# Moving the preparation of a four-part graph network into its first layer, and joining two products of its dense chain

## The chip, the core and the metric

The kernel is one program on one core of a Trainium2 chip. The metric is the device time in microseconds (us) of one execution; three runs of the kernel before gave 14,432.24, 14,436.55 and 14,463.47 us, median 14,436.55. One further execution was recorded by the profiler. The engines are PE (matrix products; PEld is its loading of the stationary operand), DVE (vector), ACT (scalar), POOL (issues the indirect DMAs here, and some additions) and SP (only issues DMAs). A small q behind an engine's name (SPq) is its queue of instructions.

## What is computed

Four graph networks stand one behind the other on N = 100,000 nodes of 128 features and E = 50,000 edges, sorted by destination. After each, its output is added to its input and every row is normalized:

```python
x = layernorm(x + L0(x))   # 3 SAGE layers, each with batch norm over all nodes and relu
x = layernorm(x + L1(x))   # one layer: x @ W_self.T + mean(neighbours) @ W_neigh.T, relu
x = layernorm(x + L2(x))   # one attention layer: softmax of q.k over the edges of a node
x = layernorm(x + L3(x))   # 5 GAT layers, with a skip to x0 in the middle three:
#   c = gat(h); h = 0.8*c + 0.2*x0; h = (1-beta)*h + beta*(h @ mid_w); h = leaky_relu(h)
```

A GAT layer makes h = x @ W and two scores per node, h @ a_src and h @ a_dst. The score of an edge is leaky_relu of both with a term of its 16 attributes, (edge_attr @ We) @ a_edge. A self loop is added to every node, with the mean of its edges' attributes. A node without edges sees only its self loop, whose softmax is 1, so for it a GAT layer is the dense product alone.

## The kernel before, in words

It is a row of stages with a barrier between them (`nc.Block`): preparation in three blocks, three SAGE layers (`sage_layer`) each with its `batch_norm`, `skip_pass`, `dense_chain`, and then the stages over the edges. Only the head and the dense chain matter here.

**Preparation.** Block 1: SP loads the edge lists (`src_i`, `dst_i`, `dpad`), the edge attributes (`ea`, 127 partitions of 392 x 16 numbers and one short row), the boundary columns and the vectors for the attribute term. DVE makes masks from them (where a run of equal destinations ends, slots, counts), then for each of five GAT layers the attribute term of all edges: a product over 128x6272 (L335), a reduction (L336), a scan. Block 2: SP loads all weights, PE and DVE turn, scale and combine them. Block 3: more turned copies for the chain, after the PSUM buffers `ps` have given way to `bank` (four banks) and `pair` (two of two banks).

**SAGE layer 0.** Each engine runs a list of beats written out by hand. In each beat, up to two groups of 512 nodes go through the dense product; from beat 8 on, each beat also takes b, four columns of edges (512 edges). 98 such b are gathered in 14 groups of seven. POOL issues two gathers per column, one for sources (L659) and one for destinations (L664), at most two groups ahead of DVE.

**Batch norm of layer 0.** SP loads the finished edge rows into one of two buffers of 28 columns, POOL scatters them column by column (L1135), and SP reloads a buffer once all its 28 scatters have landed. The other engines compute the norm's factors; ACT does one root.

**The dense chain.** 196 groups q of 512 nodes go through all dense products from the mean layer to the last GAT layer in a software pipeline. In slot n each engine works on several groups at different depths, in an order written out by hand. For GAT layer 0: `layer_0` makes x0 (transposed) in bank 1, ACT writes it to `x0t` with the bias (`bias_0`, L1691); `scores_0` makes the two scores into the top of pair 0 (L1598), ACT copies them into `y2` (L1697); one slot later `rows(q, 0)` makes rows and the scores of layer 1 by a product of x0t with `turn_w` (identity and two columns, 130 wide, L1644) into pair 0, and ACT copies these to `rows_o` (L1711). Pair 0 is also used by `rows(q, 2)`, pair 1 by layers 1 and 3. The wait of `rows(q, 0)` reads:

```python
pe.wait_ge(d_x0.h, d_x0.at(q + 1))
pe.wait_ge(d_scr.h, d_scr.at(min(q + 2, NGD)))
```

DVE does the leaky relu (`leak`, L1773), the residuals (L1800), the statistics of three normalizations (`stats`, `aggregate`, `add_eps` L1818, `invert`, `shift` L1827); ACT the root (L1716), the copies out of PSUM and the scalings (`scale`, L1728). The order of ACT in a slot is: lift MEAN, root, x0t, score copy, rows 0, lift ATT, wt 1 (L1704), scale MEAN, wt 2, lift OUT, scale ATT, rows 2, wt 3, scale OUT.

Of the kernel before, what the change touches and what calls it, by code (L numbers as in the profile page):

```python
# [27 lines left out]
P = 128  # L28
D = 128
# [45 lines left out]
def gnn(nc, t, out):  # L75
# [19 lines left out]
    ctx, front, early = ExitStack(), ExitStack(), ExitStack()  # L95
    with ctx, nc.allow_non_contiguous_dma(reason="single columns of weights and of edge lists"):
# [5 lines left out]

        def tmp(name, shape, dt=F32):
            return early.enter_context(nc.sbuf_tensor(name, shape, dt))
# [62 lines left out]
        back_m = sb("back_m", [P, P])  # L167
        fixo = sb("fixo", [P, D])
# [11 lines left out]
        zrow = tmp("zrow", [P, COLS])  # L180
        dstf = tmp("dstf", [P, COLS])
        slot_i = tmp("slot_i", [P, COLS + 1], I32)
        sl_all = tmp("sl_all", [P, COLS])
        dpad = tmp("dpad", [P, COLS], I32)
        ea = tmp("ea", [P, COLS * ED])
        eat = tmp("eat", [P, COLS * ED])
        vrow = tmp("vrow", [P, LAYERS * ED])
        e4 = tmp("e4", [P, LAYERS])
        raw_w = tmp("raw_w", [P, 11, D])
        qw = tmp("qw", [P, D + 1])[:, :]  # L190
        gat_raw = tmp("gat_raw", [P, LAYERS, D])
        mixed = tmp("mixed", [P, 3, D])
        spread = tmp("spread", [P, 4 + LAYERS, D])
        vec = tmp("vec", [P, 24])

        ps = [early.enter_context(nc.psum_tensor(f"ps{i}", [P, 512], F32)) for i in range(8)]
# [18 lines left out]
        NLOAD = [0]  # L215
        with nc.Block() as block:
            def edge_load(sp, dst_ap, dram, s, w=1):

                n = 0
                src_v = dram[0:ROWS * COLS] if w == 1 else dram[0:ROWS * COLS, :]  # L220
                pat = "(p j) -> p j" if w == 1 else "(p j) k -> p (j k)"
                sp.dma_start(dst_ap[0:ROWS, 0:COLS * w], src_v.rearrange(pat, p=ROWS)).then_inc(s.h, 16)
                n += 16
                if REST:
                    src_v = dram[ROWS * COLS:E] if w == 1 else dram[ROWS * COLS:E, :]
                    sp.dma_start(dst_ap[ROWS:ROWS + 1, 0:REST * w], src_v.rearrange(pat, p=1)).then_inc(s.h, 16)
                    n += 16
                return n

            bnd = fx[:, 0:2].bitcast(I32)  # L230

            @block.sync
            def _(sp):

                sp.wait_ge(d2a.h, d2a.at(1))
                sp.wait_ge(pool_s.h, pool_s.at(1))
                n = edge_load(sp, src_i, t["src"], load)
                n += edge_load(sp, dst_i, t["dst"], load)
                n += edge_load(sp, dpad, t["dst"], load)
                n += edge_load(sp, ea, t["edge_attr_16"], load, ED)  # L240
                dd = t["dst"].rearrange("(e o) -> e o", o=1)
                sp.dma_start(bnd[1:LIVE, 0:1], dd[COLS - 1:COLS - 1 + (LIVE - 2) * COLS + 1:COLS, :]).then_inc(load.h, 16)
                sp.dma_start(bnd[0:LIVE - 1, 1:2], dd[COLS:COLS + (LIVE - 2) * COLS + 1:COLS, :]).then_inc(load.h, 16)
                n += 32

                for l in range(LAYERS):
                    sp.dma_start(eat[0:ED, l * D:(l + 1) * D], t["L3_gnn_Wes"][l]).then_inc(load.h, 16)
                    for k in range(ED):
                        sp.dma_start(eat[k:k + 1, (LAYERS + l) * D:(LAYERS + l + 1) * D],
                                     t["L3_gnn_a_edges"][l:l + 1, :]).then_inc(load.h, 16)  # L250
                    n += 16 + 16 * ED
                NLOAD[0] = n
                sp.wait_ge(load.h, load.at(n))

                sp.sem_inc(a2d.h, 1)

            @block.gpsimd
            def _(pool):
                pool.iota(slot_i[:, :], [[1, COLS + 1]], base=N, channel_multiplier=COLP)
                pool.memset(ea[:, :], 0.0)  # L260
                pool.memset(ident[:, :], 0.0).then_inc(pool_s.h, 1)
                pool.wait_ge(pool_s.h, pool_s.at(1))
                pool.affine_select(out=ident[:, :], in_=ident[:, :], compare_op=ALU.not_equal, fill=1.0, base=0,
                                   pattern=[[-1, P]], channel_multiplier=1).then_inc(pool_s.h, 1)

                pool.wait_ge(d2p.h, d2p.at(2))
                pool.affine_select(out=chain_m[:, :], in_=chain_m[:, :], compare_op=ALU.is_gt, fill=0.0, base=0,
                                   pattern=[[1, P]], channel_multiplier=-1).then_inc(pool_s.h, 1)
                pool.affine_select(out=chain_pen[:, :], in_=chain_pen[:, :], compare_op=ALU.is_gt, fill=0.0, base=0,
                                   pattern=[[-1, P]], channel_multiplier=1).then_inc(pool_s.h, 1)  # L270
# [97 lines left out]
        p2d.base += 2  # L368
        load.base += NLOAD[0]

# [2637 lines left out]
```

## Time and profile before

| | us |
|---|---|
| three runs, median | 14,436.55 |
| profiled execution, own time | 14,421.56 |
| its span, first to last instruction | 14,419.7 |
| PE, DVE, ACT, POOL busy | 9,249; 8,937; 6,667; 7,108 |
| preparation, up to the first gather | 329.8 |
| SAGE layer 0, up to its barrier | 1,525 |
| its batch norm, last scatter begins | 2,041.6 |
| dense chain, first to last of its slots | 5,290 to 8,440 |

Times inside the execution are counted from the first instruction. The busy shares are averages over stages with different limits, so each stage has to be read by itself. A row of the timeline that stands for several like instructions has their count at its end (x8); what stands in brackets is the idle time of the engine ahead of it and what ended it, as inferred from the events of semaphores.

### The profile page before, as it was taken

The page shows a single profiled execution, that of the slowest core. Times are in us where ns is not written, and L with a number is a line of the kernel's source. Part 1 is how long each engine was busy: PE and PEld are TensorE (multiplying, and loading weights), DVE is VectorE, ACT ScalarE, POOL GpSimd, SP SyncE. Part 2 cuts the span into 40 slices and gives each one's busy share as a digit, 9 for nine tenths or more (in the row PEclk, how much of TensorE's full clock was granted, in tenths as well). Part 3 has the DMA queues.
Part 4 walks back from the last instruction along what each step waited for, and adds up shares of the span by engine and source line. Part 5 has one row for each costly group of instructions (what it writes and reads, how often), then busy time and mean ns, then how long its engine had stood idle before and what let it go on. Part 6 is the DMA issues. An engine that isn't in the chain of part 4 may idle for free. (4 is left out here: it accounts for less than half of the span.)

```text
span 14419.7 us, 187861 instructions
## 1 busy us (share of the span) xinstructions
PE 9249.4 (64%) x50850; PEld 7047.3 (49%) x50850; DVE 8937.1 (62%) x29335; ACT 6666.9 (46%) x15824; POOL 7108.4 (49%) x6482
## 2 busy tenths in 40 slices
PE   0566116666667779999999967746655465655840
PEld 0565116666665557777777755524433343333420
DVE  3788128877885556666666644435547687877940
ACT  0444015544545656666666644424435454444333
POOL 1777576646650012222222233347637676676757
PEclk9899558878779999999999988878778888888765
DMA  1555235545447863333333333323326565555642
GB/s 37 179 189 178 79 110 164 163 135 166 162 150 224 262 199 133 134 136 132 135 135 134 130 108 106 100 75 97 92 70 191 166 183 149 164 168 149 182 120 82
DMA packets 1073925, 2043.01 MB, mean 142 GB/s; under 512 B 179270, under 2 KB 338342, under 8 KB 1069182
## 3 DMA queue, kind: packets, MB, share of 16 engines
q1 hardware_dynamic: 897214, 1684.01, 35.1%
q0 software_dynamic: 175680, 347.00, 9.9%
q8 instruction: 434, 7.11, 0.2%
q14 instruction: 597, 4.89, 0.1%
HBM read 1063.76 MB, written 982.31 MB: 142 GB/s over the span
## 5 line engine op out<-in xcount | busy, mean ns | idle before, releaser
L2511 POOL DMA_INDIRECT grows<-gat_tab,new_i x1568 | 1701.7, 1085 | 827.8 <-issue 503.4
L1773 DVE SCALAR_TENSOR_TENSOR hl<-wt 128x512 f32<-128x512 f32 x588 | 524.7, 892 | 1143.8 <-ACT wt L1704 1143.8
L1526 POOL TENSOR_TENSOR res<-y,norm_rows 128x512 f32<-128x512 f32 x196 | 248.7, 1269 | 1996.9 <-ACT y L1728 1996.9
L2016 POOL DMA_INDIRECT grows<-tab_y,new_i x784 | 761.4, 971 | 863.2 <-DVEq L2310 470.0
L2611 PE MATMUL pair<-turn_w,h_b 128*128 128x130 f32 x3144 | 504.5, 309 | 651.5 <-DVE h_b L2790 579.7
L749 PE MATMUL bank<-sage_r,s_ht 128*128 128x128 f32 x4704 | 689.9, 293 | 298.6 <-DVE s_out L1020 133.8
L638 POOL TENSOR_TENSOR acc_p<-acc_p,s_out 128x512 f32<-128x512 f32 x392 | 592.6, 1512 | 524.1 <-DVE s_out L1024 518.5
L759 PE MATMUL bank<-ident,s_y 128*128 128x128 f32 x1179 | 269.6, 369 | 885.7 <-ACT s_y L846 884.2
L1728 ACT ACTIVATE y<-uo,mvs 128x128 f32<-128x128 f32 x1568 | 646.6, 485 | 409.1 <-DVE mvs L1827 409.1
L825 ACT ACTIVATE s_ht<-bank,bn_col 128x512 f32<-128x512 f32 x392 | 304.6, 777 | 1136.7 <-PE bank L741 1134.5
L1526 POOL TENSOR_TENSOR res<-yin,norm_rows 128x512 f32<-128x512 f32 x196 | 332.8, 1699 | 995.0 <-DMA yin<-tab_y 992.4
L749 PEld LDWEIGHTS bank<-sage_r,s_ht 128*128 128x128 f32 x4704 | 620.2, 205 | 365.8 <-issue 298.1
L2329 DVE BATCH_NORM_STATS2 st6e<-pair 128x6 f32<-128x128 f32 x786 | 175.4, 286 | 998.2 <-PE pair L2100 998.2
L2611 PEld LDWEIGHTS pair<-turn_w,h_b 128*128 128x128 f32 x3144 | 433.7, 213 | 728.0 <-DVE h_b L2790 635.4
L741 PE MATMUL bank<-ident,s_xin 128*128 128x128 f32 x2352 | 443.6, 322 | 531.0 <-DMA s_xin<-sage_tab 523.7
L2773 DVE SCALAR_TENSOR_TENSOR y_b<-st_b,sc_all,hsa 128x128 f32<-128x128 f32 x1960 | 675.9, 345 | 124.9 <-ACT hsa L2644 124.7
L1644 PEld LDWEIGHTS pair<-turn_w,hl 128*128 128x128 f32 x4704 | 609.7, 192 | 212.8 <-issue 211.8
L846 ACT ACTIVATE s_y<-s_state,inv_cnt 128x128 f32<-128x128 f32 x1176 | 375.7, 390 | 723.0 <-DVE s_state L946 723.0
L2761 DVE SCALAR_TENSOR_TENSOR st_b<-st_b,x_all,grows 128x128 f32<-128x128 f32 x1960 | 676.9, 345 | 17.6
L2779 DVE SCALAR_TENSOR_TENSOR fixv<-st_b,fixm,fixv 128x128 f32<-128x128 f32 x1960 | 671.9, 343 | 0.0
L2575 PE MATMUL bank<-ident,y_b 128*128 128x128 f32 x1965 | 342.4, 302 | 511.0 <-DVE y_b L2773 498.4
L2575 PEld LDWEIGHTS bank<-ident,y_b 128*128 128x128 f32 x1965 | 268.3, 157 | 779.8 <-DVE y_b L2773 587.9
(485 smaller groups left out, 31405.8 us busy)
## 6 DMA issues: line engine op xcount, KB each, us to landing
gat_tab<-rows_o SPq DMA_DIRECT2D x776, 260.0 KB, 2.6
gat_tab<-eo SPq DMA_DIRECT2D x392, 260.0 KB, 2.8
spare<-gat_tab SPq DMA_DIRECT2D x392, 260.0 KB
sage_tab<-s_out SPq DMA_DIRECT2D x388, 256.0 KB
spare<-own_x SPq DMA_DIRECT2D x294, 256.0 KB, 2.7
zin<-sage_tab SPq DMA_DIRECT2D x146, 512.0 KB, 4.6
tab_y<-sk_yo SPq DMA_DIRECT2D x146, 512.0 KB, 7.3
tab_y<-y SPq DMA_DIRECT2D x194, 260.0 KB, 2.3
```

What stands on the lines that cost most here:

```text
L638: pool.tensor_tensor(acc_p[0:m], acc_p[0:m], outd[0:m, q % DR, :, 0:D], ALU.add).then_inc(d_summed.h, 1)
L749: mm = pe.matmul(O_D[:, j * D:(j + 1) * D], s_ht[:, q % 2, j * D:(j + 1) * D], wr, start=True, stop=True)
L1526: pool.tensor_tensor(res[k][:, q % RES[k]], a, bc(b, GT), ALU.add).then_inc(d_res[k].h, 1)
L1644: mm = pe.matmul(o[:, at:at + W], a[:, k * D:(k + 1) * D], turn_w[:, l, :], start=True, stop=True)
L1728: ins = act.activation(o[:, q % 3, j, 0:D], uo[k][:, q % 2, j, :], ACT.Identity, bias=mvs[:, n % 2, k, j, 0:1], scale=mvs[:, n % 2, k, j, ...
L2016: pool.indirect_dma_start(out=arow[:, c % ring, :], out_offset=None, in_=src_tab[:, :], in_offset=bass.IndirectOffsetOnAxis(ap=new_i[:, c: ...
L2511: pool.indirect_dma_start(out=grows[:, c % ring, :], out_offset=None, in_=tab[:, :], in_offset=bass.IndirectOffsetOnAxis(ap=new_i[:, c:c + ...
L2575: mm = pe.transpose(bank[b % 2][:, j * D:(j + 1) * D], y_b[:, b % 3, j, :], ident[:, :])
L2611: mm = pe.matmul(pair[0][:, at:at + W], h_b[:, b % 4, j * D:(j + 1) * D], turn_w[:, L, :], start=True, stop=True)
L2761: done["c", c] = go.mark(dve.scalar_tensor_tensor(st_b[:, b % 4, j, :], before, x_all[:, 0, c:c + 1], grows[:, c % ring, 0:D], ALU.mult, A ...
L2773: ins = dve.scalar_tensor_tensor(y_b[:, b % 3, j, :], s, sc_all[:, c:c + 1], hsa[:, b % 3, j, :], ALU.mult, ALU.add)
L2779: done["f"] = go.mark(dve.scalar_tensor_tensor(fixv[:, :], s, fixm[:, c:c + 1], fixv[:, :], ALU.mult, ALU.add))
```

## The change

Blocks 1 and 2 of the preparation are taken apart. Loads of the edge lists and the masks go into the SAGE layer 0 block, each engine's part ahead of or between its beats. The edge attributes, all weights but the first layer's, and everything computed from them go into the block of the first batch norm, where ACT issues the loads. Block 3 goes ahead of the dense chain and also makes two joined operands. In the chain, `scores_0` and `rows(q, 0)` become one set of four products of 132 columns in slot n-7, with a weight that holds W, W times the scores of layer 1, and the scores of layer 0; DVE takes the result out of PSUM and adds the bias, in place of two copies on ACT.

In the cut diff below, `index_loads` goes on with the two boundary columns (on `ld_dst`) and the two weights of layer 0 (`ld_w`); `late_loads` waits until DVE has cleared `ea`, and goes on with 124 small loads (85 for the attribute term, 18 of 128x128, 21 of one column); `late_consts` stands behind DVE's part of the norm and ends with what block 2 computed, at the same sizes. The blocks shown are, in order: the new helpers, POOL, SP, PE and DVE of SAGE layer 0, ACT of the batch norm, its two new functions, and PE, ACT and DVE of the dense chain.

```diff
+        def index_loads(sp):
+            sp.wait_ge(d2a.h, d2a.at(1))
+            edge_load(sp, src_i, t["src"], ld_idx)
+            edge_load(sp, dst_i, t["dst"], ld_idx)
+            edge_load(sp, dpad, t["dst"], ld_dst)
+...
+        def chain_masks(pool):
+            pool.wait_ge(d2p.h, d2p.at(2))
+            pool.affine_select(out=chain_m[:, :], ...).then_inc(pool_s.h, 1)
+            pool.affine_select(out=chain_pen[:, :], ...).then_inc(pool_s.h, 1)
+        def chain_count(pe):
+            pe.wait_ge(pool_s.h, pool_s.at(3))
+            pe.matmul(T_B[:, 0:1], chain_m[:, :], lrow[:, 0:1], ...).then_inc(p2d.h, 1)
 ...
+                    if first:
+                        index_consts(pool)
+                        pool.wait_ge(ld_idx.h, ld_idx.at(IDX))
...
+                        if first and b == CB:
+                            chain_masks(pool)
...
+                    if first:
+                        index_loads(sp)
...
+                        if first and n == 20:
+                            norm_loads(sp)
...
+                        if first and n == 2:
+                            chain_turn(pe)
+                        if first and n == 6:
+                            chain_count(pe)
...
+                    if first:
+                        index_masks(dve, go)
...
+                        if first and n == 4:
+                            chain_equal(dve, go)
+                        if first and n == 7:
+                            chain_counts(dve, go)
...
                 def _(act):
-                    act.wait_ge(d2a.h, d2a.at(1))
+                    if l == 0:
+                        late_loads(act)
+                    act.wait_ge(d2a.h, d2a.at(1 + (l == 0)))
                     act.activation(sums[:, 4:5], sums[:, 2:3], ACT.Sqrt).then_inc(a2d.h, 1)
+        def late_loads(act):
+            act.wait_ge(d2a.h, d2a.at(1))
+            n = edge_load(act, ea, t["edge_attr_16"], load, ED)
...
+        def late_consts(dve, go):
+            dve.wait_ge(load.h, load.at(NLOAD[0]))
...
+            for l in range(LAYERS):
+                for h in range(4):
+                    go(dve.tensor_tensor(part, ea3[:, h * QC:(h + 1) * QC, :], v, ALU.mult))
+                    go(dve.tensor_reduce(edge_c[:, l, h * QC:(h + 1) * QC], part, AX, ALU.add))
...
...
-                    def scores_0(q):
+                    def rows_0(q):
+                        pe.wait_ge(d_ht[OUT].h, d_ht[OUT].at(q + 1))
                         if q >= 1:
+                            pe.wait_ge(d_row[0].h, d_row[0].at(q))
                             pe.wait_ge(d_scr.h, d_scr.at(q))
-                        if q >= 2:
-                            pe.wait_ge(d_row[0].h, d_row[0].at(q - 1))
                         if q >= 4:
                             pe.wait_ge(d_row[2].h, d_row[2].at(q - 3))
-                        for j in range(GT):
-                            mm = pe.matmul(pair[0][:, 2 * W + 2 * j:2 * W + 2 * j + 2], yt[2][:, q % 2, j * D:(j + 1) * D],
-                                           gat_s[:, 0, :], start=True, stop=True)
-                        mm.then_inc(d_sc.h, 1)
+                        for k in range(GT):
+                            at = k // 2 * GT * D + k % 2 * (W + 2)
+                            mm = pe.matmul(pair[0][:, at:at + W + 2], yt[2][:, q % 2, k * D:(k + 1) * D], cat_w[:, :],
+                                           start=True, stop=True)
+                        mm.then_inc(d_nm[0].h, 1)
...
+                        if l == 2:
+                            pe.wait_ge(d_row[0].h, d_row[0].at(min(q + 4, NGD)))
+                            pe.wait_ge(d_scr.h, d_scr.at(min(q + 4, NGD)))
...
-                        if has(n - 8):
-                            rows(n - 8, 0)
...
-                            scores_0(n - 7)
-                        if has(n - 8):
-                            lift_rows(n - 8, 0)
...
+                    def take_0(q):
+                        dve.wait_ge(d_nm[0].h, d_nm[0].at(q + 1))
...
+                        for b in range(2):
+                            ins = dve.tensor_tensor(rows_o[0][:, q % 3, 2 * b:2 * b + 2, :], v[:, b, :, 0:W], bc(cat_b[:, :], 2),
+                                                    ALU.add)
+                        ins.then_inc(d_row[0].h, 1)
+                        dve.tensor_copy(y2[:, q % 3, :, D:W].rearrange("p (b j) s -> p b j s", b=2), v[:, :, :, W:W + 2])\
+                           .then_inc(d_scr.h, 1)
...
                             residual(n - 1, MEAN)
+                        if has(n - 7):
+                            take_0(n - 7)
                         if n >= 2:
                             invert(n - 1)
```

## Rows read from the trace of the kernel before

**Rows 1.** The windows view, two stretches: length, busy us per engine, TensorE clock, DMA share, GB/s.
```profile
200.00:300.00 100.00, 0.59 (x2) 0.50 (x2) 77.78 (x41) 0.00 (x0) 5.75 (x1) 1.00 0.06 13
6500.00:7000.00 500.00, 457.56 (x2804) 355.71 (x2803) 317.96 (x1149) 315.35 (x731) 130.82 (x95) 0.97 0.37 136
```

**Rows 2.** The timeline of the DMA queue SP at the start (start us, us, line, out<-in).
```profile
9.38 0.35 SPq L222 DMA_DIRECT2D src_i<-in_src_dram  x1
...
12.69 7.93 SPq L226 DMA_DIRECT2D dst_i<-in_dst_dram  x1
```

**Rows 3.** The DMA view from 9 to 160 us.
```profile
DMA packets 832, 3.82 MB, mean 25 GB/s; under 512 B 292, under 2 KB 704, under 8 KB 704
...
q1 hardware_dynamic: 832, 3.82, 6.2%
...
ea<-in_edge_attr_dram SPq DMA_DIRECT2D x1, 3111.5 KB
```

**Rows 4.** The timeline of DVE: first mask instruction, and first of the third block.
```profile
182.06 0.17 DVE L286 CAST fx<-fx 128x2 f32<-128x2 int32 x1 [172.76 <-SPq L255]
...
326.48 0.23 DVE L524 COPY turn_w<-ident 128x128 f32<-128x128 f32 x1 [0.53 <-PEq L382]
```

**Rows 5.** The source view of one of the two gathers of layer 0, L659 (ns min/median/max, first and last start).
```profile
L659 POOL DMA_INDIRECT s_rows<-in_x_dram,src_i x392: 940/947/2026, 329.8 to 1428.2; - x196
```

**Rows 6.** The waits view from 329 to 1525 us (us in total, times, longest).
```profile
DVE s_out L1020 <- DMA s_rows<-in_x_dram,src_i: 73.9, 12, 8.7
...
DVE own_fix L915 <- DMA s_own<-in_x_dram,dst_i: 26.9, 1, 26.9
```

**Rows 7.** The source view of the scatter, L1135 (as rows 5).
```profile
L1135 POOL DMA_INDIRECT sage_tab<-s_rows,scat_i x392: 980/982/1023, 1532.6 to 2040.3; - x196
```

**Rows 8.** The timeline of DVE and POOL at 199 us.
```profile
198.85 6.74 DVE L335 TENSOR_TENSOR eat<-ea,vrow 128x6272 f32<-128x6272 f32 x1
199.01 6.74 POOL L269 TENSOR_SCALAR_AFFINE_SELECT chain_pen<-chain_pen 128x128 f32<-128x128 f32 x1
```

**Rows 9.** The source view of L1526, one instruction per slot of the chain.
```profile
L1526 POOL TENSOR_TENSOR res<-yin,norm_rows x196: 1260/1719/1732, 5290.1 to 8281.8; 128x512 f32<-128x512 f32 x196
```

**Rows 10.** The timeline of ACT in one slot.
```profile
6516.25 0.69 ACT L1704 ACTIVATE wt<-bank,bias_c 128x512 f32<-128x512 f32 x1
...
6520.72 0.21 ACT L1716 ACTIVATE sds<-mvs 128x12 f32<-128x12 f32 x1 [1.77 <-DVE mvs L1818]
6520.83 0.67 ACT L1691 ACTIVATE x0t<-bank,bias_c 128x512 f32<-128x512 f32 x1
6521.40 0.16 ACT L1697 COPY y<-pair 128x8 f32<-128x8 f32 x1
...
6524.12 0.69 ACT L1704 ACTIVATE wt<-bank,bias_c 128x512 f32<-128x512 f32 x1 [0.22 <-PE bank L1608]
6526.94 1.65 ACT L1728 ACTIVATE y<-uo,mvs 128x128 f32<-128x128 f32 x4 [2.12 <-DVE mvs L1827]
```

**Rows 11.** The timeline of PE in the same slot.
```profile
6518.26 0.95 PE L1598 MATMUL pair<-gat_s,yt 128*128 128x2 f32 x8
6519.30 1.13 PE L1577 MATMUL bank<-mean_w,yt 128*128 128x128 f32 x8
6521.66 1.13 PE L1644 MATMUL pair<-turn_w,x0t 128*128 128x130 f32 x8 [1.23 <-ACT x0t L1691]
```

**Rows 12.** The timeline of DVE in the same slot.
```profile
6516.97 0.71 DVE L1773 SCALAR_TENSOR_TENSOR hl<-wt 128x512 f32<-128x512 f32 x1 [0.73 <-ACT wt L1704]
...
6520.51 0.17 DVE L1818 TENSOR_SCALAR mvs<-mvs 128x12 f32<-128x12 f32 x1
6520.59 0.69 DVE L1787 TENSOR_TENSOR uo<-bank,norm_rows 128x512 f32<-128x512 f32 x1
6524.84 0.69 DVE L1773 SCALAR_TENSOR_TENSOR hl<-wt 128x512 f32<-128x512 f32 x1 [3.56 <-ACT wt L1704]
```

**Rows 13.** The timeline of DVE: the addition of 128 columns out of PSUM.
```profile
1518.78 0.29 DVE L1071 TENSOR_TENSOR fixt<-bank,fixv 128x128 f32<-128x128 f32 x1 [0.95 <-PE bank L815]
```

More of the change, by code:

```diff
@@ L569, in gnn @@
         pos_f = sg("pos_f", [P, CN])
+        zrow = sg("zrow", [P, COLS])
+        dstf = sg("dstf", [P, COLS])
+        slot_i = sg("slot_i", [P, COLS + 1], I32)
+        sl_all = sg("sl_all", [P, COLS])
+        dpad = sg("dpad", [P, COLS], I32)
+        bnd = fx[:, 0:2].bitcast(I32)
+        T_A, T_B = pair[1][:, 0:GT * D], pair[1][:, GT * D:2 * GT * D]
+        ps = [*(b[:, :] for b in bank), pair[0][:, 0:GT * D], pair[0][:, GT * D:2 * GT * D], T_A, T_B]
+        ld_idx, ld_dst, ld_w = sem("ld_idx"), sem("ld_dst"), sem("ld_w")
         x_in = [sem(f"x_in{k}") for k in range(XIN)]
@@ new lines, in norm_loads, with index_consts @@
+        def norm_loads(sp):
+            for l in range(3):
+                for k, name in enumerate(("L0_gnn_b", "L0_gnn_gamma", "L0_gnn_beta")):
+                    sp.dma_start(bn_par[:, k, l:l + 1], t[name][l].rearrange("(p o) -> p o", o=1)).then_inc(load.h, 16)
+        def index_consts(pool):
+            pool.iota(slot_i[:, :], [[1, COLS + 1]], base=N, channel_multiplier=COLP)
+            pool.memset(ident[:, :], 0.0).then_inc(pool_s.h, 1)
+            pool.wait_ge(pool_s.h, pool_s.at(1))
+            pool.affine_select(out=ident[:, :], in_=ident[:, :], compare_op=ALU.not_equal, fill=1.0, base=0,
+                               pattern=[[-1, P]], channel_multiplier=1).then_inc(pool_s.h, 1)
@@ L638, in total_d @@
                         pool.tensor_tensor(acc_p[0:m], acc_p[0:m], outd[0:m, q % DR, :, 0:D], ALU.add).then_inc(d_summed.h, 1)
-                    if not first:
+                    if first:
+                        index_consts(pool)
+                        pool.wait_ge(ld_idx.h, ld_idx.at(IDX))
+                    else:
                         pool.wait_ge(n_zero.h, n_zero.at(1))
@@ L722, in _ @@
                     if first:
+                        sp.wait_ge(load.h, load.at(16 * 9))
                         sp.wait_ge(fix_own.h, fix_own.at(1))
@@ new lines, in gnn @@
+        vec, qw, vrow, e4 = flat_z[:, 0:24], flat_z[:, 128:128 + D + 1], flat_z[:, 384:384 + LAYERS * ED], flat_z[:, 512:512 + LAYERS]
+        assert 4 * QC == COLS and COLS * ED <= RING * D and 2 * LAYERS * D + QC * ED <= XIN * UN * (D + 1)
+        raw = [raw_w[:, i, :] for i in range(8)]
+        mean_ws, mean_wn, att_ww, att_ws, kw, mids = raw[0], raw[1], raw[2], raw[3], raw[4], raw[5:8]
+        gat_raw_t = [gat_raw[:, l, :] for l in range(LAYERS)]
+        mbeta = [mixed[:, l, :] for l in range(3)]
@@ L1692, in bias_0 @@
                            .then_inc(d_x0.h, 1)
-                    def scores_0(q):
-                        act.wait_ge(d_sc.h, d_sc.at(q + 1))
-                        act.copy(y2[:, q % 3, :, D:W], pair[0][:, 2 * W:2 * W + 2 * GT].rearrange("p (j s) -> p j s", s=2))\
-                           .then_inc(d_scr.h, 1)
                     def bias(q, l):
```

589 lines of the change are left out of this document (280 added, 309 removed).

## The prediction, made before the change was run

> **What bounds the kernel now.** I read the windows view first, then the timeline of each stretch that the diff touches, then the waits. The kernel is a row of stages with a barrier between them, so each edit is priced in its own stage. The preparation ahead of layer 0 computes nothing of the graph: from 200 to 300 us PE is busy 0.6 us and DVE 78 [rows 1]. The first gather of layer 0 starts only at 329.8, and the two kinds follow one another 1.40 us apart, (1428.2 - 329.8)/(2 x 391) [rows 5]. From there POOL sets the pace of layer 0: DVE waited for gathered rows in 12 of its 14 groups of seven beats, 6.2 us each time [rows 6], so DVE has that much to spare per group. In the batch norm behind layer 0, POOL issues 392 scatters from 1532.6 to 2040.3, one per 1.298 us [rows 7]; the other engines are idle there after some 10 us. The dense chain runs one slot per (8281.8 - 5290.1)/195 = 15.34 us [rows 9].
>
> What bounds that slot decides the size of the second gain. PE looks like the bound: busy 457.6 of 500 us, clock 0.97 [rows 1]. But it stands still 1.23 us each slot ahead of L1644 [rows 11]. The profile names x0t as the releaser, at 6521.50; the code says that rows(n-8, 0) reads the x0t of the slot before, and that the wait that ends last is d_scr, the small score copy of ACT that ends at 6521.56 [rows 10]. So the slot is a closed ring over ACT and DVE, and PE fits into it. Follow it from leak 3 on DVE at 6516.97 to add_eps at 6520.51 [rows 12]; ACT's root at 6520.72, x0t, score copy, then a wait for PE's rows 0, their copy, the lift of ATT, and wt of layer 1 at 6524.12 [rows 10]; leak 1 at 6524.84 [rows 12]; scale MEAN at 6526.94 [rows 10], which runs without a pause to wt of layer 3 and the next leak 3.
>
> **The change, part by part.** First, the start. SP's first load now waits for five memsets only, at about 2.6 us instead of 9.38, as two memsets of 5.3 us are gone from ahead of it. The POOL gathers need only src and dst. Before, the fourth load of these was released at 12.69 + 7.93 = 20.62, which is 11.2 us after the first [rows 2], and one list lasts about 8 us (three lists and ea, 3.82 MB at 25 GB/s, one after another [rows 3]). So both lists are there at 2.6 + 11.2 + 8 = 22, and the gathers start at about 23. That is 329.8 - 23 = 307 us earlier. Bounds: if dpad, the boundary columns and the wait behind them count too, 45 us and a gain of 285; no case for over 312.
>
> What could take the place of that wait: DVE's masks need dpad (about 30 us) and last some 12 us from the instruction that stood at 182.06 [rows 4], so to about 42, and the memsets of the layer to 47. The first beat with edges needs the first 56 gathers, 56 x 1.40 = 78 us after the first of them, at 101. Before, DVE had done its eight dense beats 26.9 us ahead of that point [rows 6], in some 49 us, and now it starts 20 to 24 us later against POOL: at least 3 us to spare. But PE's beat 6 now waits for POOL's first affine_select, queued behind those 56 gathers; behind it stand two dense beats, 11 us, and DVE's beat 8. DVE enters the edges some 8 to 11 us late. It has 6.2 us per group to spare, so POOL, two groups ahead, never notices: nothing. Without that cover it would cost 11.
>
> The third block (326.5 to 329.8 [rows 4, 5]) is moved ahead of the chain, with a second round trip over PE and seven more copies: 3.3 + 2.5, say 6 us there; bounds 4 and 10.
>
> Second, the batch norm. ACT issues ea and 124 small loads, then its root; DVE then does what lay in the preparation, under 110 us of work. ACT's issue is held while ea moves, as SP's was: about 130 us, then 124 issues at the 0.4 us of SP's [rows 2]: 180 us, root, and DVE until about 290 us after the start of the stage. The scatters last 508 us [rows 7]: hidden by 200 us. What is not hidden is what both share. (a) The ea load has 127 partitions, and with it on the queue the 16 DMA engines are busy 6.2%, one in sixteen [rows 3]: one engine carries 3111.5 KB for about 127 us at 25 GB/s. A scatter spreads over all engines, and SP may reload a group's slots only when all its 28 scatters have landed. If that engine served nothing else, group 0 would land after 127 us, while POOL has issued two groups after 2 x 28 x 1.298 = 73 us: a stall of 54 us. If it shares without harm, 0. I take 25, the middle, as half of its turns should go to the scatters. (b) DVE's TENSOR_TENSOR over SBUF holds POOL: an affine_select begun at 199.01 ended with the 6.74 us product of DVE [rows 8]. The 20 quarter products last 5 x 6.74 = 34 us; a scatter in progress needs the port for part of its time, so 10 of bounds 0 and 34. Together +35, bounds 0 and 88.
>
> Third, the chain. Removed from PE: the score products, 0.95 us (6518.26), and rows 0, an equal set moved up to that place with 132 columns for 130. Product MEAN at 6519.30 stays [rows 11]; it also waits for DVE's residual. ACT loses the score copy, the wait for PE, and the copy of rows 0: from root to wt of layer 1 took 6524.12 - 6520.72 = 3.40 us [rows 10]. Left are the root's 0.11, x0t 0.57, and the lift of ATT 0.5: 1.18. So the ring loses 2.2 us. PE must have layer 1's product by 6521.9: product MEAN 6519.30 + 0.97, turn 0.43, product 1.06 = 21.76; it just holds. Added on DVE, between residual MEAN and the reciprocal and so in the ring: two additions of 260 columns out of PSUM and a copy of 8. 512 columns take 0.69 [rows 12], 128 take 0.29 [rows 13]: 0.29 + 132 x 1.04 ns = 0.43 each, with the overlap of 0.09 seen between neighbours 0.34; twice, and 0.09 for the copy: 0.77. Bounds 0.60 (one pass over 520 columns) and 1.2 (no overlap). Net 2.20 - 0.77 = 1.43 us per slot, to about 13.9; 196 slots carry it: 280 us. Bounds 1.0 and 1.6 per slot: 196 and 314. PE's own work is 15.34 - 1.35 idle - 0.95 = 13.0, so it does not bind yet, and its turn at pair 0 (rows 2 behind take_0) comes a good 1 us after take_0 ends.
>
> **Sum.** Own time of the profiled execution 14,421.6; -307 + 6 + 35 - 280 = -546: 13,876. The median of the three runs lies 15 us above the profiled one, so 13,890.
>
> **The rivals.** (A) As forecast, within the bounds of each term: 0.62, 13,820 to 13,960. (B) The chain gives little: PE at 13.0 of 13.9 us has three tenants in pair 0, and take_0 stands behind leak 1 and a residual on DVE; if rows 2 has to wait 1.8 us for it, PE's 13.0 becomes 14.8 and the slot saves 0.5, 98 us: 14,070. For it: PE is already 92% busy [rows 1]. Against: the order above. 0.13. (C) The scatter stage is hit with the full 88 us: 13,943. For it: one engine, whole group awaited; against: the scatters fill little of it. 0.13. (D) The chain gives more, as DVE's two waits in the ring also shrink, or the start hides more: 13,800. 0.07. (E) The preparation is late in its new place, ACT's loads going on past 508 us: 200 us of margin must go; each microsecond more costs one; 14,000 at 300 us over expectation. 0.03. (F) Slower: PE's clock falls in the chain because PE now waits for the ring in each slot. At clock 0.97 its work is 13.0 us; the start gains 266 net, so the slot must grow by 1.36 to 16.7, which needs a mean clock of 0.97 x 13.0/16.7 = 0.75. Against: PE will be busy 13.0 of 13.9, denser than now. 0.02, 14,690 at a clock of 0.70, where the slot is 18.0.
>
> The Trainium skill, "TensorE: Matmul & The Clock Gate", section "What's actually happening", says that the slow clock is the default and activity lifts it. The trace agrees so far that the dense chain has 0.97.
>
> **How the numbers follow.** The time is A's. The range of 8 in 10 goes from 13,800, D, to 14,030, which leaves out B and F and half of E. A change under 0.2%, 29 us, can't be told from none. Faster has A to E: 0.97; same 0.01, for mishaps that cancel; slower 0.02.
>
> **What would show it.** First gather at 23 us; layer 0 as long as before (about 1195 us from first gather to barrier); the scatters from first to last 508 + 35 us, with POOL waiting once or twice for s_rows while ea lands; DVE done long before them; slots of the chain 13.9 us apart, no wait ahead of wt of layer 1, scale MEAN 0.8 us further behind leak 1 than now. The prediction is wrong if layer 0 gets longer by what the start gave, if scatter gaps go on after ea has landed, or if PE waits in the chain are gone while slots stay above 14.8.

## The result, and the profile after

| | before | after | after, second series |
|---|---|---|---|
| median of four (us) | 14,444.5 | 13,806.5 (13,791 to 13,815) | 13,759.2 (13,750 to 13,766) |
| ratio to before, with its 95% interval | 1 | 0.9556 [0.954, 0.9573] | 0.9542 [0.9526, 0.9558] |
| span of the profiled execution | 14,419.7 | 13,806.0 | 13,747.4 |

The forecast was 13,890, range 13,800 to 14,030, chance of faster 0.97. The change is faster, and the time lies in the range, near its lower end; the second series (where before gave 14,420) is 41 us below it. Stage by stage, in the profiled executions of the first series:

| stage | before | after | difference | forecast |
|---|---|---|---|---|
| start to first gather | 329.8 | 20.9 | -308.9 | -307 |
| first gather of layer 0 to first scatter | 1,202.8 | 1,196.6 | -6.2 | 0 |
| first to last scatter | 507.7 | 557.3 | +49.6 | +35 |
| last scatter to the start of the chain, with the third block | 3,249.8 | 3,252.8 | +3.0 | +6 |
| start of the chain to the first gather behind it | 3,163.0 | 2,754.4 | -408.6 | -280 |
| the rest | 5,966.6 | 6,024.0 | +57.4 | 0 |

The head is read first, in the kernel after. POOL's timeline at the start:

```profile
20.86 1.12 POOL L470 DMA_INDIRECT s_rows<-in_x_dram,src_i  x1 [18.89 <-DMA dst_i<-in_dst_dram]
```

The waits of layer 0 in it (as rows 6), where DVE waits for gathered rows and PE for POOL's mask:

```profile
DVE s_out L843 <- DMA s_rows<-in_x_dram,src_i: 49.3, 11, 5.3
...
PE pair L327 <- POOL chain_m L313: 15.8, 1, 15.8
```

POOL's wait for reloaded slots in the batch norm:

```profile
POOL sage_tab L1122 <- DMA s_rows<-sage_tab: 130.9, 3, 101.1
```

The source view of the scatter, now L1122 (as rows 7):

```profile
L1122 POOL DMA_INDIRECT sage_tab<-s_rows,scat_i x392: 980/982/2062, 1217.5 to 1774.8; - x196
```

ACT's issues in that stage, up to its root, and POOL's row behind its longest new stall:

```profile
1216.76 0.51 ACTq L273 DMA_DIRECT2D s_own<-in_edge_attr_dram  x1
...
1217.71 65.96 ACTq L974 DMA_DIRECT2D s_xin<-in_L_gnn_Wes_dram  x1
...
1318.75 35.64 ACTq L974 DMA_DIRECT2D s_xin<-in_L_gnn_a_edges_dram  x16
...
1394.25 0.20 ACT L1139 ACTIVATE sums<-sums 128x1 f32<-128x1 f32 x1
```
```profile
1354.84 0.98 POOL L1122 DMA_INDIRECT sage_tab<-s_rows,scat_i  x1 [24.49 <-DMA s_rows<-sage_tab]
```

The first gather is 309 us earlier [rows 2, 5]. Of POOL's three waits for s_rows one is the start of the stage (101.1); the two others, 5.3 and 24.5 us, are new, and the second ends at 1354.84, just when ACT's issues run freely again: small loads are held from 1217.71 to 1354.41 behind the edge attributes. The largest scatter is 2,062 ns for 1,023 [rows 7]. ACT's root comes 178 us after the stage's start, DVE is done at 1,511.9, 295 us after the start (forecast about 290) and 263 us ahead of the last scatter: hidden, as forecast.

The chain, as rows 9 and 10 to 12: L1567 once per slot, then one slot of ACT, DVE and PE in the kernel after.

```profile
L1567 POOL TENSOR_TENSOR res<-yin,norm_rows x196: 1262/1718/1729, 5027.6 to 7636.3; 128x512 f32<-128x512 f32 x196
```
```profile
6507.44 0.21 ACT L1747 ACTIVATE sds<-mvs 128x12 f32<-128x12 f32 x1 [1.78 <-DVE mvs L1860]
...
6508.59 0.70 ACT L1735 ACTIVATE wt<-bank,bias_c 128x512 f32<-128x512 f32 x1
6512.16 1.65 ACT L1759 ACTIVATE y<-uo,mvs 128x128 f32<-128x128 f32 x4 [2.87 <-DVE mvs L1869]
```
```profile
6509.32 0.69 DVE L1801 SCALAR_TENSOR_TENSOR hl<-wt 128x512 f32<-128x512 f32 x1 [1.33 <-ACT wt L1735]
6509.93 0.69 DVE L1842 TENSOR_TENSOR uo<-uo,res 128x512 f32<-128x512 f32 x1
6510.53 0.76 DVE L1818 TENSOR_TENSOR rows_o<-pair,cat_b 128x260 f32<-128x260 f32 x2
6511.21 0.16 DVE L1821 COPY y<-pair 128x8 f32<-128x8 f32 x1
6511.28 0.22 DVE L1865 RECIPROCAL mvs<-sds 128x12 f32<-128x12 f32 x1
```
```profile
6504.11 1.06 PE L1640 MATMUL pair<-cat_w,yt 128*128 128x132 f32 x8
6506.02 1.13 PE L1618 MATMUL bank<-mean_w,yt 128*128 128x128 f32 x8 [0.84 <-DVE uo L1842]
```

Root to wt of layer 1 is 1.15 us for 3.40 [rows 10] (forecast 1.18), and take_0 holds the ring for 6511.28 - 6510.53 = 0.75 (forecast 0.77). From one root of ACT to the next the slot is 13.81 us (6507.44, and 6521.25 in the slot behind), forecast 13.9.

So why did the chain give 409 us and not 280? In the kernel before the slots weren't all alike. Two successive roots of ACT (L1716) in it stand at 6403.56 and 6420.54: 16.98 us. By this row of each slot, 118 slots last 15.30 us and 71 are longer, nearly all of 16.97, in runs of 8 or 9 with 13 to 15 short ones between. The windows view of one long slot of the kernel before, cut at PE's pause, then what PE did behind it (columns as rows 1 and rows 11):

```profile
6403.30:6404.50 1.20, 0.00 (x0) 0.02 (x1) 0.80 (x3) 0.85 (x3) 0.00 (x0) 1.00 0.28 104
6404.50:6407.50 3.00, 2.99 (x13) 2.97 (x14) 0.00 (x0) 0.71 (x2) 0.00 (x0) 0.52 0.00 0
6407.50:6408.60 1.10, 1.10 (x4) 0.37 (x3) 0.00 (x0) 0.47 (x1) 0.00 (x0) 0.76 0.00 0
6408.60:6420.20 11.60, 11.51 (x75) 8.87 (x73) 9.13 (x34) 7.99 (x18) 4.12 (x3) 1.00 0.39 147
```
```profile
6404.51 1.98 PE L1644 MATMUL pair<-turn_w,x0t 128*128 128x130 f32 x8 [1.23 <-ACT x0t L1691]
6406.28 1.06 PE L1558 MATMUL bank<-ident,y 128*128 128x128 f32 x4
6407.14 1.47 PE L1608 MATMUL bank<-x0t,both_w 128*128 128x512 f32 x2
```

Right behind PE's pause the granted clock is 0.52, the lower of its two levels (1.2 for 2.4 GHz), for about three microseconds. Rows 0 takes 1.98 us for 1.13 [rows 11], the turn 1.06 for 0.60, layer 1's product 1.47 for 1.02, and all three stand in the ring, so the slot grows by 1.67. Over the chain the long slots cost 114 us. The mean clock of 0.97 [rows 1] hides that. A window of two milliseconds inside the chain, of before and of after:

```profile
5500.00:7500.00 2000.00, 1832.94 (x11072) 1424.54 (x11073) 1257.40 (x4526) 1253.65 (x2897) 519.58 (x378) 0.96 0.37 134
```
```profile
5500.00:7500.00 2000.00, 1877.16 (x11587) 1430.36 (x11585) 1555.74 (x5645) 1327.94 (x3044) 598.96 (x435) 1.00 0.42 155
```

After has one slot over 13.86 us in the whole steady chain. The 409 us are thus 186 x 1.50 = 279 from the ring, 114 from long slots that are gone, and 15 left over, at the chain's ends.

### The profile page after: what moved, and what is told of

Read it like the earlier page. It is cut to its first block and busy times, and to the rows that moved or that the text cites. A ratio compares the mean times of both kernels' runs of the same rounds, so it can differ in the third digit from the quotient of the medians.

```text
span 13806.0 us, 184949 instructions
## 1 busy us (share of the span) xinstructions
PE 8959.7 (65%) x49289; PEld 6778.8 (49%) x49289; DVE 9086.0 (66%) x29960; ACT 6512.5 (47%) x15432; POOL 7155.3 (52%) x6481
## 5 line engine op out<-in xcount | busy, mean ns | idle before, releaser
L2555 POOL DMA_INDIRECT grows<-gat_tab,new_i x1568 | 1737.3, 1108 | 845.3 <-issue 503.4
L1567 POOL TENSOR_TENSOR res<-y,norm_rows 128x512 f32<-128x512 f32 x196 | 248.5, 1268 | 1605.6 <-ACT y L1759 1605.6
L1567 POOL TENSOR_TENSOR res<-yin,norm_rows 128x512 f32<-128x512 f32 x196 | 332.3, 1696 | 999.9 <-DMA yin<-tab_y 997.0
```

Source lines behind the costliest of these rows:

```text
L1567: pool.tensor_tensor(res[k][:, q % RES[k]], a, bc(b, GT), ALU.add).then_inc(d_res[k].h, 1)
L2555: pool.indirect_dma_start(out=grows[:, c % ring, :], out_offset=None, in_=tab[:, :], in_offset=bass.IndirectOffsetOnAxis(ap=new_i[:, c:c + ...
```

## The experiments

The kernels of a series share its runs of the kernel before (medians 14,418, 14,420 and 14,414). The expectations of the first of these series started from the 13,806 of the kernel after; it took 13,759 when it was run again (below), so they lie up to 47 us too high.

**Is the extra gain the chain's own, or the head's?** The whole of `dense_chain` of before in the kernel after; the diff names the two versions by a comment only.

```diff
-        def dense_chain():   # rows_0 with cat_w, take_0
+        def dense_chain():   # scores_0, rows(q, 0), two copies on ACT, as before
```

> The head of the kernel after (preparation split, third block in its new place) with the dense chain of the kernel before. Theory 1 (the extra gain in the chain, 409 us for a forecast of 280, is the chain's own: in the kernel before 71 of its slots last 16.97 us for 15.30, because the granted clock is 0.52 for 3 us right behind PE's idle 1.23 us, and the new order takes that idle time away): the chain is as slow as before, 3,163 us from its start to the next gather, with about 71 long slots; time 14,215 us, or 14,160 if the 54 us that the GAT edge layers lost are tied to the new chain as well. Theory 2 (the clock in the chain depends on what runs ahead of it, the head, and not on the chain's order): short slots only, chain 3,050, time 14,100. In both the first gather is at 21 us and the scatters of the batch norm take 557 us.

Measured: 14,165.9 us, ratio 0.9833 [0.9817, 0.9849]. The chain takes 3,153.8 us, with 66 long slots, and a granted clock of 0.97. Theory 1. The head alone gives 252 us (14,418 - 14,165.9); from there to the kernel after it is 407 (14,165.9 - 13,759.2), and the stage view of the second series has 412.5 for the chain.

**What are the +50 us between the scatters?** First the load of the edge attributes, cut in two.

```diff
-            n = edge_load(act, ea, t["edge_attr_16"], load, ED)
+            for lo, hi in ((0, 112), (112, ROWS)):
+                act.dma_start(ea[lo:hi, 0:COLS * ED], ...).then_inc(load.h, 16)
```

> The kernel after with the load of the edge attributes of 127 partitions cut in two loads, 112 partitions (7 for each of 16 engines, if they are dealt out evenly) and 15; nothing else. Theory 1 (POOL's stalls of 29.8 us in the batch norm come from one DMA engine that carries 3.1 MB by itself and delays the reload of a slot buffer): the scatters take 557 - 30 = 527 us, ACT's issue is held some 30 us instead of 135, time 13,775 us. Theory 2 (any load of 3.1 MB beside the scatters delays them, by its bytes): the scatters still take 545 to 557 us, time 13,795 to 13,810.

Measured: 13,729.5 us, ratio 0.9521 [0.9503, 0.9538]. POOL's waits in the stage (cf. the three of after) and the scatters:

```profile
POOL sage_tab L1130 <- DMA s_rows<-sage_tab: 100.4, 1, 100.4
```
```profile
L1130 POOL DMA_INDIRECT sage_tab<-s_rows,scat_i x392: 982/983/2187, 1226.1 to 1755.0; - x196
```

Both stalls are gone and 528.9 us remain. In the seven profiled executions that have this stage as in the kernel after, it lasts 557.3 to 562.3 us, 561.7 in the second series of after and 560.0 in the kernel of the experiment above, which ran in the same series as this one: 31 to 33 us less. The bytes are the same, so the stalls came from how the load was spread over the engines. ACT's queue in the DMA view shows it, first in the kernel after (1217 to 1350 us), then here (1225 to 1265 us):

```profile
q10 hardware_dynamic: 182, 3.08, 5.6%
```
```profile
q10 hardware_dynamic: 3103, 4.43, 47.7%
```

5.6% of 16 engines is about one engine. The Trainium skill, "DMA: Bandwidth & Descriptors", section "Why a DMA increments its semaphore by 16 and not by 1", gives a load the largest number of engines up to 16 that divides its slowest dimension on both sides, and names one engine for 127 partitions; worked out by it, 112 partitions get 16 and 15 get 15. The runs agree so far: 5.6% of 16 engines for the one load, 47.7% with the two. How the one engine shares its turns between the queues is not shown by any of them.

Then the products of DVE, left out.

```diff
-                    go(dve.tensor_tensor(part, ea3[:, h * QC:(h + 1) * QC, :], v, ALU.mult))
-                    go(dve.tensor_reduce(edge_c[:, l, ...], part, AX, ALU.add))
+                    go(dve.tensor_reduce(edge_c[:, l, ...], ea3[:, h * QC:(h + 1) * QC, :], AX, ALU.add))
```

> The kernel after without the 20 quarter products of the edge attributes in the batch norm (the reductions read the attributes themselves, so the attribute term isn't weighted; this part of the computation is left out). Theory 1 (the scatters under a TENSOR_TENSOR over SBUF take 2.06 to 2.19 us for 0.98, about one per product, and those under a reduction don't): all scatters 0.98 us, first to last 560 - 20 x 1.1 = 538 us, time 22 us less, 13,737. Theory 2 (DVE's work as such slows POOL, reductions too): scatters still up to 2 us, 550.

Measured: 13,745.4 us, ratio 0.9535 [0.9519, 0.9551]; by the whole time that can't be told from the kernel after, but the stage can be read.

```profile
L1121 POOL DMA_INDIRECT sage_tab<-s_rows,scat_i x392: 982/985/1477, 1226.0 to 1767.8; - x196
```

541.8 us for 561.7, 19.9 less (about 2 of them in stalls that were a little shorter), and no scatter of 2 us is left: theory 1. POOL and then DVE of the kernel after (second series) show it one by one: a scatter that starts inside a product takes 2.19 or 2.06 us, the one beside a reduction 0.98.

```profile
1407.68 2.19 POOL L1122 DMA_INDIRECT sage_tab<-s_rows,scat_i  x1 [0.30 <-issue]
1410.17 0.98 POOL L1122 DMA_INDIRECT sage_tab<-s_rows,scat_i  x1 [0.30 <-issue]
1411.46 2.06 POOL L1122 DMA_INDIRECT sage_tab<-s_rows,scat_i  x1 [0.30 <-issue]
```
```profile
1407.22 1.79 DVE L1051 TENSOR_TENSOR s_xin<-s_own,s_zg 128x1568 f32<-128x1568 f32 x1
1409.05 1.78 DVE L1052 TENSOR_REDUCE edge_c<-s_xin 128x98 f32<-128x1568 f32 x1
1410.87 1.79 DVE L1051 TENSOR_TENSOR s_xin<-s_own,s_zg 128x1568 f32<-128x1568 f32 x1
```

Both long scatters end 0.86 us behind the end of their product (1409.87 behind 1409.01, 1413.52 behind 1412.66), and so, within 0.01 us, do all 20 that start inside one of the 20 products. Such a scatter is held until the product is over: 2.05 to 2.19 us for the 16 that start early in it, 1.52 for the four that start late.

**Is the slot the ring, with take_0 in it?** take_0 moved into DVE's pause ahead of leak 1.

```diff
+                            take_0(n - 7)
                         if has(n - 8):
                             leak(n - 8, 1)
                         if has(n - 1):
                             residual(n - 1, MEAN)
-                            take_0(n - 7)
```

> The kernel after with take_0 ahead of leak 1 and residual MEAN on DVE, in the 1.33 us that DVE is idle there. Theory 1 (the slot is the ring over ACT and DVE, and take_0 with its 0.75 us is a term of it): slots of 13.81 - 0.75 = 13.06 us; PE's work is 12.97, so 13.1; 187 steady slots x 0.7 = 131 us less, 13,675 us. Theory 2 (PE or its order already binds at 13.8): slots unchanged, 13,805. Between them, a ring half as long as thought because product MEAN then waits for its bank: 13.45, 13,740.

Measured: 13,618.1 us, ratio 0.9449 [0.9433, 0.9464]. Every steady slot lasts 13.06 us, as the ring has it, and the chain 143.7 us less (2,606.8 for 2,750.5). PE is now busy 99% of the same window, so it has hardly anything left to give.

```profile
5500.00:7500.00 2000.00, 1984.15 (x12245) 1511.85 (x12244) 1644.66 (x5971) 1402.54 (x3215) 632.13 (x459) 1.00 0.44 163
```

**What lets the clock fall?** My theory was PE's pause. Two kernels lengthen it in the kernel after: take_0's additions twice, and take_0 three times.

```diff
+                            dve.tensor_tensor(dup[:, q % 3, 2 * b:2 * b + 2, :], v[:, b, :, 0:W], bc(cat_b[:, :], 2), ALU.add)
```

> The kernel after with take_0's two additions done a second time, into a scratch buffer that nobody reads. The ring gets 0.68 us longer, the slot 14.49: 187 x 0.68 = 127 us more, 13,935 us. Theory 1 (the clock falls behind a long enough pause of PE): PE's pause ahead of product MEAN grows from 0.84 to 1.52 us, more than the 1.23 of the kernel before, so slots with a granted clock of 0.5 behind it come back, a third of them or more, each 0.8 to 1.7 us longer: 50 to 110 us on top, 13,985 to 14,045 us. Theory 2 (the low clock of the kernel before was due to something else than the pause): clock 1.00 all through, 13,935 us.

Measured: 13,897.7 us, ratio 0.9641 [0.9625, 0.9657]; slots of 14.48 us. PE's pause and the window:

```profile
6506.05 1.13 PE L1619 MATMUL bank<-mean_w,yt 128*128 128x128 f32 x8 [1.38 <-DVE uo L1845]
```
```profile
5500.00:7500.00 2000.00, 1811.40 (x11052) 1367.79 (x11051) 1575.83 (x5664) 1267.35 (x2905) 570.75 (x415) 1.00 0.40 147
```

> The kernel after with take_0's two additions and its copy done three times, twice into scratch buffers: the slot is 13.81 + 2 x (0.67 + 0.08) = 15.3 us, the length that the slots of the kernel before have, and PE pauses about 2.1 us ahead of product MEAN. If the low clock needs a long enough pause, or a slot of just this length, long slots come back (a third of the slots, each 1 to 1.7 us longer: 14,100 to 14,140 us). If it needs the order of the kernel before (score products and pause close together), clock 1.00 and 187 x 1.49 = 279 us more than the kernel after: 14,035 to 14,085 us.

Measured: 14,045.8 us, ratio 0.974 [0.9723, 0.9756]; slots of 15.29 us, pauses of 1.39 and 0.72.

```profile
5500.00:7500.00 2000.00, 1726.45 (x10470) 1295.78 (x10468) 1598.91 (x5885) 1198.69 (x2748) 540.58 (x393) 1.00 0.38 140
```

The theory falls, at least for this order of work. With a longer pause than the kernel before, a slot of the same length, and PE less busy (86% for 92%), the clock stays at 1.00. The pause here stands ahead of product MEAN, and in the kernel before ahead of rows 0. The other half of the test fills the pause in the kernel before, once with a second set of score products, once with a second product of layer 0.

```diff
-                        for j in range(GT):
+                        for j in [*range(GT)] * 2:
                             mm = pe.matmul(pair[0][:, 2 * W + 2 * j:2 * W + 2 * j + 2], ..., gat_s[:, 0, :], ...)
```

> The kernel before with the eight passes of scores_0 (0.95 us on PE) issued twice; the second set writes the same numbers again. The ring over ACT and DVE is not touched: PE's pause ahead of rows 0 shrinks from 1.23 to about 0.35 us. If PE's idle time ahead of rows 0 is what lets the granted clock fall to 0.52 there, the 71 long slots of 16.97 us go, the slot is 15.30 us throughout, and the kernel gets 105 us faster although PE does more. If idle time as the profile counts it doesn't decide (the kernel with the longer take_0 paused 1.38 us with a clock of 1.00), the long slots stay: same time within 15 us. A pure loss would be the slots getting 0.9 us longer because PE binds: 170 us slower.

Measured: 14,416.1 us, ratio 0.9996 [0.9987, 1.0006]; 69 long slots.

```profile
6511.35 1.84 PE L1598 MATMUL pair<-gat_s,yt 128*128 128x2 f32 x16
...
6514.77 1.13 PE L1644 MATMUL pair<-turn_w,x0t 128*128 128x130 f32 x8 [0.58 <-ACT x0t L1691]
```
```profile
5500.00:7500.00 2000.00, 1928.21 (x12065) 1526.28 (x12063) 1269.47 (x4533) 1253.58 (x2895) 520.43 (x378) 0.96 0.36 135
```

```diff
+                        pe.matmul(bank[1][:, :], gat_w[:, 0, :], yt[2][:, q % 2, :], start=True, stop=True)
                         pe.matmul(bank[1][:, :], gat_w[:, 0, :], yt[2][:, q % 2, :], start=True, stop=True)
```

> The kernel before with the product of layer 0 (512 columns, 0.86 us at the full clock) issued twice; the second one writes the same numbers again. As in the run beside it PE's pause ahead of rows 0 shrinks to about 0.4 us, but with other work than the score products. If the long slots go here and not there, it is the kind of work in the stretch ahead of rows 0 and not the pause alone that the clock follows: 105 us faster. If they go in both, it is the pause; if in neither, something else (the length of the slot itself): same time.

Measured: 14,322.3 us, ratio 0.993 [0.9913, 0.9946]; 4 slots over 15.36 us. The same pause, and the clock is up.

```profile
6509.11 1.13 PE L1645 MATMUL pair<-turn_w,x0t 128*128 128x130 f32 x8 [0.61 <-ACT x0t L1692]
```
```profile
5500.00:7500.00 2000.00, 1921.12 (x11759) 1456.30 (x11758) 1318.39 (x4700) 1297.56 (x3007) 540.08 (x393) 1.00 0.38 140
```

A kernel that does 196 more products of 512 columns, all for nothing, is 98 us faster than before. PE's busy time does not tell it from the run ahead of it: 96% in both. Last, the score products back in the kernel with take_0 three times, behind rows 0.

```diff
+                        for k in range(GT):
+                            pe.matmul(pair[0][:, 264 + 2 * k:266 + 2 * k], yt[2][...], gat_s[:, 0, :], ...)
```

> The kernel after with the long take_0 (slots of 15.29 us, clock 1.00, pause of 1.39 us ahead of product MEAN, 14,046 us), and behind rows 0 the eight passes of the score products of the kernel before, 0.95 us, into columns that nobody reads. PE then pauses only 0.5 us there, and the ring is untouched. Theory 1 (the clock falls where the score products and a pause stand close together, as in the kernel before and in the one with the scores twice, and not behind a pause alone): granted clock of 0.5 in some stretches behind it, mean 0.97 or less, and, as product MEAN is next to the ring, up to a third of the slots longer: 14,046 to 14,150 us. Theory 2 (the score products have no part in it): clock 1.00, slot 15.29, 14,046 us.

Measured: 14,066.9 us, ratio 0.9762 [0.9745, 0.9778]; slots of 15.29 us.

```profile
6502.59 0.95 PE L1646 MATMUL pair<-gat_s,yt 128*128 128x2 f32 x8
6504.05 1.13 PE L1620 MATMUL bank<-mean_w,yt 128*128 128x128 f32 x8 [0.51 <-DVE uo L1851]
```
```profile
5500.00:7500.00 2000.00, 1828.21 (x11510) 1412.04 (x11509) 1600.18 (x5890) 1198.77 (x2749) 540.94 (x393) 1.00 0.38 140
```

Clock 1.00, so theory 1 as I had put it falls too; 16 of the 21 us more lie at the chain's ends, where four slots last 16 to 19 us. Side by side (us in one slot):

| kernel | slot | score products | pause | clock | long slots |
|---|---|---|---|---|---|
| before | 15.30 | 0.95 | 1.23 | 0.96 | 71 |
| scores twice | 15.30 | 1.84 | 0.58 | 0.96 | 69 |
| layer 0 twice | 15.30 | 0.95 | 0.61 | 1.00 | 4 |
| scores back, long take_0 | 15.29 | 0.95 | 0.51 | 1.00 | 4 |
| take_0 three times | 15.29 | 0 | 1.39 (and 0.72) | 1.00 | 1 |
| take_0 longer | 14.48 | 0 | 1.38 | 1.00 | 2 |
| after | 13.81 | 0 | 0.84 | 1.00 | 1 |

Of the few long slots of the last five kernels, nearly all stand at the ends of the chain. Neither the pause alone, nor the length of the slot, nor PE's busy share, nor the presence of the score products tells which kernel falls. What the runs show: the low clock costs the kernel before about 100 us (98 by the run with layer 0 twice, 114 by its long slots); it came in the order of the kernel before, where the score products, product MEAN and the pause follow one another ahead of rows 0, with the score products once or twice; and it ended with a second product of layer 0 ahead of them, as with the new order, where the score products were back in one kernel and absent in the others. What exactly the clock follows stays open.

The Trainium skill, "TensorE: Matmul & The Clock Gate", section "What's actually happening", has the lower level as the default that activity lifts. The trace agrees so far that a second product of layer 0 lifted the mean clock of the two milliseconds from 0.96 to 1.00; a second set of score products left it at 0.96.

**Does the loss in the last stages belong to the kernel?** In the first series the gathers of the GAT edge layers took 54 us more (L2555; L2511 before: 11338.9 to 13801.3, 2,462.4 us). The same program again:

> The kernel after, unchanged, timed beside the others. The first profile of it had 54 us more in the GAT edge layers than the kernel before and than three kernels with the same dense chain as before or after (2,516.9 from first to last gather for 2,462 to 2,469). If that was one execution's or one session's variation, it now has 2,465 +- 5 there, a span of 13,755 to 13,765 us, and is 1.046 times as fast as the kernel before. If it belongs to the kernel, the 2,517 and 13,806 come back.

Measured: 13,759.2 us, ratio 0.9542 [0.9526, 0.9558]. This row in the first series, then in the second:

```profile
L2555 POOL DMA_INDIRECT grows<-gat_tab,new_i x1568: 938/944/3537, 10668.4 to 13185.3; - x196
```
```profile
L2555 POOL DMA_INDIRECT grows<-gat_tab,new_i x1568: 938/944/2739, 10668.6 to 13130.2; - x196
```

2,461.6 us, and 2,459 to 2,475 in all the other kernels run: the 54 us were of that series and not of the program. Why that series had them stays open. The scatter stage took 561.7 and the chain 2,750.5 there, a difference to before of +54 and -412.5.

**Together.** Both helpful edits, and then also the quarter products' factor read from PSUM.

> The kernel after with both changes that helped alone: the edge attributes loaded as 112 and 15 partitions, and take_0 ahead of leak 1. If the two are independent: 13,759 - 29 (stalls of POOL in the batch norm) - 141 (slots of 13.06 for 13.81 us) = 13,589 us, 0.942 of the kernel before.

Measured: 13,589.4 us, ratio 0.9429 [0.9414, 0.9445], as the sum had it. Its scatters, still with the long ones under the products:

```profile
L1130 POOL DMA_INDIRECT sage_tab<-s_rows,scat_i x392: 982/985/2179, 1218.6 to 1747.9; - x196
```

```diff
-                v = vrow[:, l * ED:(l + 1) * ED].unsqueeze(1).to_broadcast([P, QC, ED])
+                v = ps[2][:, l * ED:(l + 1) * ED].unsqueeze(1).to_broadcast([P, QC, ED])
```

> The kernel with both helpful changes, and the quarter products read their factor from PSUM, where PE left it, in place of the copy in SBUF. Theory 1 (the hold on POOL comes with both operands in SBUF): scatters 0.98 us throughout, first to last 529 - 22 = 507 us, 13,567 us. Theory 2 (one large operand in SBUF is enough, or the output): no change, 529 and 13,589.

Measured: 13,576.7 us, ratio 0.942 [0.9405, 0.9436].

```profile
L1130 POOL DMA_INDIRECT sage_tab<-s_rows,scat_i x392: 981/982/1091, 1224.7 to 1733.0; - x196
```

508.3 us for 529.3, and the stage as it was before the change (507.7 [rows 7]), with the whole preparation beside it. Theory 1: all 20 products still take 1.79 us each, and no scatter is held. Of the 21 us in the stage 13 show in the whole time. The Trainium skill, "SBUF — State Buffer", section "SBUF: two separate sides", has a DVE operation with two inputs in SBUF take the ports that it shares with POOL for its whole length, against a POOL operation that reads SBUF. The trace agrees: scatters of up to 2.19 us with both inputs there, ending 0.86 us behind the product, and of at most 1.09 with one input in PSUM. This is the fastest version, 183 us below the kernel after.

## Why the prediction was right, and where it wasn't

- Start, -307: measured -308.9. The chain of loads was read rightly.
- Layer 0, nothing: -6.2 (second series -2.6). PE did wait 15.8 us for POOL's affine_select, and POOL, which sets the pace, did not notice; DVE waited 49.3 us for gathered rows where it had waited 73.9 [rows 6]. The lateness was paid out of that cover.
- Third block, +6: +3.0, a little below the lower bound of 4.
- Scatter stage, +35: +49.6 (second series +54). Both mechanisms were the forecast ones and both were undersized: the stalls 30 to 33 us for 25, the products 20 to 21 us for 10. The second was worked out as a share of the product's time; in fact a scatter that starts inside a product waits for its end, and each of the 20 products catches one: 15 or 16 of them lose 1.1 to 1.2 us, the others 0.4 to 0.5. For the stalls the prediction had also worked out 23 by the Trainium skill. Rival C with its 88 didn't come, and E didn't either, with 263 us to spare.
- Chain, -280: -408.6, outside its bounds of 196 to 314. **This is the term that failed.** Its working for the ring held, with 1.50 us gained per slot for 1.43: measured 1.15 for the 1.18 forecast, 0.75 for 0.77, a slot of 13.81 for 13.9. What was wrong is the step "the dense chain runs one slot per 15.34 us": this average of first and last start held 118 slots of 15.30, 71 of 16.97 and short ones at the ends. The pause of 1.23 us was seen and called harmless because PE fits into the ring; and the 0.97 was read as a clock that is nearly full, where it was a clock at half speed for 3 us, in a third of the slots, just where the ring runs through PE. That is 114 us outside the sum. Rival D had this sign and this time (13,800), but for another reason: shorter waits of DVE in the ring, or a start that hides more. The wait ahead of the root stayed (1.78 us for 1.77 [rows 10]), and the start gave 309 for 307. Rival F asked whether the clock would fall; I didn't ask whether it could rise.
- The later stages, 0: +57.4 in the first series, 54 of it in the GAT gathers and not of the program; -3.9 in the second.
- From the profiled execution to the median, +15: -2.

The time was in the range but 84 us below the point (131 in the second series), and outside the bounds of A's own range, 13,820 to 13,960. That it was in the range at all is luck: the 54 us of that series hid part of the chain's excess. Without them the first series would stand at about 13,752, and the second does stand 41 us below the range.

## What to carry to other kernels

Look at a software pipeline slot by slot before pricing it: here an average period and a mean clock of 0.97 hid that more than a third of the slots ran at half clock for three microseconds. Ahead of a moved DMA ask how many engines carry it (127 partitions: one), and cut it so that all do; ahead of a vector product beside POOL's indirect DMAs ask where its two inputs lie. What fits beside a long stage costs nothing in itself, but what it shares with that stage cost 54 us here, and two small edits took all of it back.

## What the hardware showed that I had not expected

Adding products that nobody reads made the kernel 98 us faster (14,322 for 14,420), since the granted clock went from 0.96 to 1.00; adding about the same time in products of two columns did nothing (14,416). A difference of 54 us in one stage was a matter of the series of runs, with unchanged code and the same median duration of its gathers (944 ns). And a scatter of POOL that starts inside a product of DVE over SBUF is held until it is over, 0.86 us behind its end: 2.06 us for 0.98, as a rule.
